# One copy of the normalised block by ScalarE as the source of both halves, three resident row blocks, and loops written out

## What was changed

For blocks 1 to 3, ScalarE copies each turned tile once from PSUM into a new buffer `whole` (`whole_x`), and both halves and `gate_x` read that buffer; TensorE's next turn waits for this copy and no longer for the low half. GpSimd adds halves for block 0 alone. `hidden` keeps three blocks of rows, and block 3 takes the place of block 0, which GpSimd clears and gathers in the second pass. Two stages of the weights move to `whole`, and the seventh piece now goes where the fourth was. The hardware loops are written out in full, and the increments `register_wait_ends`, which stood behind waits on register values, are gone.

```diff
+SLOTS = 3
...
-        hidden = sb("hidden", [P, T // P, D])
+        hidden = sb("hidden", [P, SLOTS * TT, D])
...
+        whole = sb("whole", [P, KC, BT])
...
+        def row(b, j):
+            return (b % SLOTS) * TT + j
...
-        ffn_stage = [chan[:, 2:4, :], prod[:, 0:2, :]]
-        ffn_stage += [hidden[:, t:t + 2, :] for t in range(2 * TT, 4 * TT, 2)]
-        ffn_stage += [prod[:, 0:2, :]]
+        ffn_stage = [chan[:, 2:4, :], whole[:, 0:2, :], whole[:, 2:4, :]]
+        ffn_stage += [hidden[:, t:t + 2, :] for t in range(2 * TT, 3 * TT, 2)]
+        ffn_stage += [prod[:, 0:2, :], hidden[:, 2 * TT:2 * TT + 2, :]]
...
                 if n == 6:
-                    sp.wait_ge(ffn_lo_dve, 2)
+                    sp.wait_ge(ffn_lo_dve, 4)
                 sp.dma_start(ffn_stage[n], w_ffn[:, piece(n)]).then_inc(ffn_in[n], 16)
-            with sp.Fori(0, T // P) as t:
+            for t in range(T // P):
                 sp.wait_ge(finished, t + 1)
-                sp.dma_start(out[t], hidden[:, t, :]).then_inc(stored, 16)
+                sp.dma_start(out[t], hidden[:, t % (SLOTS * TT), :]).then_inc(stored, 16)
...
             def turn_1(b, j):
-                if j >= 2 and not (isinstance(b, int) and b == 0):
-                    pe.wait_ge(x1_lo_ready, TT * b + j - 1)
+                if j >= 2 and not (b == 0):
+                    pe.wait_ge(x1_copied, TT * (b - 1) + j - 1)
...
             def high_1(b, j):
-                high_x(b, j, turn_1_bank(b, j), x1_turned, x1_buffers(b)[0], x1_hi_ready)
+                if b == 0:
+                    high_x(b, j, turn_1_bank(b, j), x1_turned, x2_hi, x1_hi_ready)
+                else:
+                    tok = slice(j * P, (j + 1) * P)
+                    act.wait_ge(x1_copied, TT * (b - 1) + j + 1)
+                    act.activation(xg_hi[:, 0:KC, tok], whole[:, :, tok], ACT.Copy).then_inc(x1_hi_ready, 1)
+
+            def whole_x(b, j):
+                if b == 1 and j == 0:
+                    act.wait_ge(ffn_lo_dve, 3)
+                elif j == 0:
+                    act.wait_ge(gated, KC * b)
+                act.wait_ge(x1_turned, TT * b + j + 1)
+                act.activation(whole[:, :, j * P:(j + 1) * P],
+                               turn[j % 2][:, :].rearrange("p (c t) -> p c t", c=KC),
+                               ACT.Copy).then_inc(x1_copied, 1)
...
             gate_tanh(0, 5)
+            whole_x(1, 0)
+            whole_x(1, 1)
             high_1(1, 0)
             high_1(1, 1)
             decays(0, 1)
             gate_tanh(0, 6)
+            whole_x(1, 2)
+            whole_x(1, 3)
             high_1(1, 2)
             high_1(1, 3)
...
-            with act.Fori(0, NB - 2) as i:
+            for i in range(NB - 2):
                 gates(i + 1, True)
                 experts(i, True)
-                for j in range(TT):
+                for j in range(0, TT, 2):
+                    whole_x(i + 2, j)
+                    whole_x(i + 2, j + 1)
                     high_1(i + 2, j)
+                    high_1(i + 2, j + 1)
...
             def low_1(b, j):
-                low_x(b, j, turn_1_bank(b, j), *x1_buffers(b), x1_hi_ready, x1_lo_ready)
+                if b == 0:
+                    low_x(b, j, turn_1_bank(b, j), x2_hi, x2_lo, x1_hi_ready, x1_lo_ready)
+                else:
+                    tok = slice(j * P, (j + 1) * P)
+                    dve.wait_ge(x1_hi_ready, TT * b + j + 1)
+                    dve.tensor_tensor(xg_lo[:, 0:KC, tok], whole[:, :, tok],
+                                      xg_hi[:, 0:KC, tok].bitcast(F32), ALU.subtract)\
+                        .then_inc(x1_lo_ready, 1)
...
             def gate_x(b, c):
-                dve.wait_ge(x1_ready, KC * b + c + 1)
+                if b == 0:
+                    dve.wait_ge(x1_ready, c + 1)
+                else:
+                    dve.wait_ge(x1_copied, TT * b)
+                    dve.wait_ge(scan_turned, TT * b)
                 dve.wait_ge(tanh_done, 2 * KC * b + 2 * c + 1)
-                dve.scalar_tensor_tensor(chan[:, c, :], mix[:, c, :], 1.0, chan[:, c, :],
+                dve.scalar_tensor_tensor(chan[:, c, :], mix[:, c, :], 1.0,
+                                         (whole if b else chan)[:, c, :],
                                          ALU.add, ALU.mult).then_inc(gated, 1)
...
-            dve.wait_ge(ffn_lo_pool, FW // PIECE - FFN_DVE)
-            dve.memset(hidden[:, 3 * TT:4 * TT, :], 0.0).then_inc(zeroed, 1)
             for c in range(KC):
                 recur(0, c)
...
             def gates(b):
                 inverse_std(b - 1, moments2, rstd2, stats2_done, rstd2_ready, 2 * (b - 1))
-                for c in range(KC):
-                    whole_x(b, c)
...
-            pool.wait_ge(ffn_lo_dve, FFN_DVE - 1)
+            pool.wait_ge(ffn_lo_dve, FFN_DVE)
+            pool.wait_ge(ffn_lo_pool, FW // PIECE - FFN_DVE)
             pool.memset(hidden[:, 2 * TT:3 * TT, :], 0.0).then_inc(pool_set, 1)
             pool.wait_ge(pool_set, 7)
             gather_text(2)
-            pool.wait_ge(zeroed, 4 + NB * BT // SEQ)
-            gather_text(3)
-            with pool.Fori(0, NB - 2) as i:
+            for i in range(NB - 2):
                 split_latents(i + 2, i)
                 gates(i + 1)
+                if i == 1:
+                    pool.wait_ge(stored, 16 * TT)
+                    pool.memset(hidden[:, 0:TT, :], 0.0).then_inc(pool_set, 1)
+                    pool.wait_ge(pool_set, 8)
+                    gather_text(3)
                 experts(i, True)
```

More of the change, by code:

```diff
@@ L131, in tower_program @@
         ffn_in = [sem(f"ffn_in{n}") for n in range(7)]
-        wait_carrier = sem("wait_carrier")
         latents_in, text_in = sem("latents_in"), sem("text_in")
@@ L201, in tower_program @@
         x1_ready = sem("x1_ready")
+        x1_copied = sem("x1_copied")
         rstd1_ready = sem("rstd1_ready")
@@ L220, in tower_program @@
         win_stage = [decay[:, 0:2, :], decay[:, 2:4, :], mix[:, 0:2, :], mix[:, 2:4, :]]
-        ffn_stage = [chan[:, 2:4, :], prod[:, 0:2, :]]
-        ffn_stage += [hidden[:, t:t + 2, :] for t in range(2 * TT, 4 * TT, 2)]
-        ffn_stage += [prod[:, 0:2, :]]
+        ffn_stage = [chan[:, 2:4, :], whole[:, 0:2, :], whole[:, 2:4, :]]
+        ffn_stage += [hidden[:, t:t + 2, :] for t in range(2 * TT, 3 * TT, 2)]
+        ffn_stage += [prod[:, 0:2, :], hidden[:, 2 * TT:2 * TT + 2, :]]
         ffn_stage = [s.rearrange("p c t -> p (c t)") for s in ffn_stage]
         def x1_buffers(b):
-            return (x2_hi, x2_lo) if isinstance(b, int) and b == 0 else (xg_hi, xg_lo)
+            return (x2_hi, x2_lo) if b == 0 else (xg_hi, xg_lo)
         def turn_1_bank(b, j):
-            return rows[j - 2] if isinstance(b, int) and b == 0 and j >= 2 else turn[j % 2]
+            return rows[j - 2] if b == 0 and j >= 2 else turn[j % 2]
         def win_raw(m):
@@ L243, in gu @@
             return w[:, at:at + P]
-        def register_wait_ends(eng):
-            eng.sem_inc(wait_carrier, 1)
         block = ctx.enter_context(nc.Block())
@@ L297, in project @@
             def project(b, j):
-                pe.wait_ge(latent_T_ready, j // 2 + 1 if isinstance(b, int) and b == 0 else b + 2)
+                pe.wait_ge(latent_T_ready, j // 2 + 1 if b == 0 else b + 2)
                 for t in (j, j + 1):
@@ L350, in gate @@
                 x_hi, x_lo = x1_buffers(b)
-                if isinstance(b, int) and b == 0:
+                if b == 0:
                     pe.wait_ge(win_hi_ready, m + 1)
@@ L358, in gate @@
                     pe.wait_ge(tanh_done, 2 * KC * b + m - 3)
-                elif not (isinstance(b, int) and b == 0):
+                elif not (b == 0):
                     pe.wait_ge(tanh_done, 2 * KC * (b - 1) + m + 5)
@@ L431, in experts @@
                 pe.wait_ge(logits_copied, b + 1)
-                register_wait_ends(pe)
                 for j in range(TT):
@@ L560, in _ @@
             pe.wait_ge(select_ready, 1)
-            with pe.Fori(0, NB - 2) as i:
+            for i in range(NB - 2):
                 gates(i + 1, True)
@@ L584, in high_1 @@
             def high_1(b, j):
-                high_x(b, j, turn_1_bank(b, j), x1_turned, x1_buffers(b)[0], x1_hi_ready)
+                if b == 0:
[3 more added lines that the diff above has]
+                    act.wait_ge(x1_copied, TT * (b - 1) + j + 1)
+                    act.activation(xg_hi[:, 0:KC, tok], whole[:, :, tok], ACT.Copy)                        .then_inc(x1_hi_ready, 1)
+            def whole_x(b, j):
[7 more added lines that the diff above has]
+                               ACT.Copy).then_inc(x1_copied, 1)
             def high_2(b, j):
@@ L600, in gate_tanh @@
             def gate_tanh(b, m):
-                if not (isinstance(b, int) and b == 0):
+                if not (b == 0):
                     act.wait_ge(scanned, KC * (b - 1) + m // 2 + 1)
@@ L767, in statistics @@
```

(35 more changed lines are left out.)

## The program it belongs to

```python
h = where(text, tok_emb[ids], codebook[ids - 8000] @ proj_w.T)      # 64 -> 512 for image ids

x = layernorm(h)                                                    # no scale, no bias
gates = einsum('bse,fe->bsf', x, W_in)                              # 512 -> 1024
gate_x, gate_a = sigmoid(gates[..., :512]), sigmoid(gates[..., 512:])
log_a = -8.0 * gate_a * tile(softplus(a_param), 4)
a = exp(log_a)
b = sqrt(1.0 - exp(2.0 * log_a)) * gate_x * x
h = h + scan(h_t = a_t * h_{t-1} + b_t)

x = layernorm(h)
w = top-2 of softmax(x @ G) over 8 experts
out = sum over experts of w_e * down_e(silu(gate_e(x)) * up_e(x)) + LoRA terms
return h + out
```

## The kernel as it stood

| what | before |
|---|---|
| device time, median of 3 runs | 345.76 us (345.29 to 346.6) |
| the profiled execution, span | 344.6 us |
| TensorE matmul busy | 309.6 us (90%) |
| VectorE busy | 229.9 us (67%) |
| ScalarE busy | 129.7 us (38%) |
| GpSimd busy | 124.9 us (36%) |
| chain that ended last, by engine | PE 65%, DVE 16%, issue 7%, POOL 5%, DMA 1% |

### Its profile

One profiled execution on the slowest core, in us unless ns is written; L12 is line 12 of the kernel. 1 busy time (PEld: TensorE's weight loads), 2 busy tenths in 40 slices (PEclk: granted clock), 3 DMA queues, 4 the chain that ended last, 5 costly groups with the idle time before them and its releaser, 6 DMA issues.

```text
span 344.6 us, 4309 instructions
## 1 busy us (share of the span) xinstructions
PE 309.6 (90%) x1446; PEld 244.2 (71%) x1446; DVE 229.9 (67%) x422; ACT 129.7 (38%) x201; POOL 124.9 (36%) x107
## 2 busy tenths in 40 slices
PE   0577976979799999999799999998899999999996
PEld 0356754858578778888578778886777777877784
DVE  5576889896978996306978995368445997364231
ACT  5133953851471731222572631214365421112210
POOL 6788869857600354002600352008000451001220
PEclk9999898999999999999999999999999999999999
DMA  3275520022000001100000001100000001100002
GB/s 111 82 265 176 201 62 1 7 77 79 0 3 0 0 2 61 61 0 0 0 0 0 0 0 61 63 1 0 0 3 0 0 2 61 61 3 0 0 30 91
DMA packets 6591, 13.47 MB, mean 39 GB/s; under 512 B 1738, under 2 KB 2073, under 8 KB 6576
## 3 DMA queue, kind: packets, MB, share of 16 engines
q1 hardware_dynamic: 4352, 10.05, 8.1%
q0 software_dynamic: 1792, 2.91, 3.1%
q10 hardware_dynamic: 432, 0.33, 0.3%
HBM read 10.90 MB, written 4.19 MB: 44 GB/s over the span
## 4 chain that ended last, share of the span: by engine, by line
PE 65%; DVE 16%; issue 7%; POOL 5%; DMA 1%; ACT 0%; DVEq 0%; POOLq 0%
PE ring L281 14%; PE ring L283 13%; PE ring L282 13%; PE rows L281 5%; PE rows L283 5%; PE rows L282 5%; DVE chan L837 3%; DVE normed L796 3%; PE turn L312 2%; PE ring L404 2%; POOL hidden L1173 2%; POOL rstd L1203 2%; DVE chan L854 1%; PE turn L343 1%; DVE ffn_lo L959 1%
## 5 line engine op out<-in xcount | busy, mean ns | idle before, releaser
L1226 POOL TENSOR_TENSOR xg_lo<-prod,xg_hi 128x512 fp32r<-128x512 f32 x20 | 33.8, 1696 | 85.8 <-ACT xg_hi L652 85.8
L281 PE MATMUL ring<-x_hi,ffn_hi 128*128 128x512 f32 x144 | 58.5, 406 | 0.0
L283 PE MATMUL ring<-x_hi,ffn_lo 128*128 128x512 f32 x144 | 56.3, 391 | 0.0
L282 PE MATMUL ring<-x_lo,ffn_hi 128*128 128x512 f32 x144 | 56.2, 391 | 0.0
L281 PE MATMUL ring<-xg_hi,win_hi 128*128 128x512 f32 (+1 forms) x108 | 41.0, 380 | 0.0
L1200 POOL TENSOR_SCALAR rstd<-moments 128x4 f32<-128x4 f32 (+1 forms) x9 | 2.4, 264 | 104.7 <-DVE moments L773 104.6
L283 PE MATMUL ring<-xg_hi,win_lo 128*128 128x512 f32 (+1 forms) x108 | 39.6, 367 | 0.0
L282 PE MATMUL ring<-xg_lo,win_hi 128*128 128x512 f32 (+1 forms) x108 | 39.6, 366 | 0.0
L281 PEld LDWEIGHTS ring<-x_hi,ffn_hi 128*128 128x128 f32 x144 | 27.0, 188 | 8.2 <-issue 2.9
L796 DVE TENSOR_SCALAR normed<-hidden,moments,rstd 128x512 f32<-128x512 f32 (+1 forms) x32 | 26.2, 839 | 9.0 <-POOL rstd L1203 8.7
L281 PE MATMUL rows<-ffn_hi,xg_hi 128*128 128x512 f32 x80 | 32.2, 403 | 0.0
(11 more groups left out here) (147 smaller groups left out, 624.5 us busy)
## 6 DMA issues: line engine op xcount, KB each, us to landing
out<-hidden SPq DMA_DIRECT2D x16, 256.0 KB, 2.0
hidden<-w_ffn SPq DMA_DIRECT2D x4, 512.0 KB, 5.8
decay<-w_in SPq DMA_DIRECT2D x2, 512.0 KB, 4.7
mix<-w_in SPq DMA_DIRECT2D x2, 512.0 KB, 6.8
prod<-w_ffn SPq DMA_DIRECT2D x2, 512.0 KB, 3.6
chan<-w_ffn SPq DMA_DIRECT2D x1, 512.0 KB, 3.7
chan<-proj ACTq DMA_DIRECT2D x1, 256.0 KB, 4.8
latents<-codebook,image_idx POOLq DMA_INDIRECT x16, 2.6
```

The costliest lines, as they stand in the source:

```text
L281: pe.matmul(acc, w_hi, x_hi, start=first, stop=False)
L282: pe.matmul(acc, w_hi, x_lo, start=False, stop=False)
L283: return pe.matmul(acc, w_lo, x_hi, start=False, stop=last)
L1226: pool.tensor_tensor(xg_lo[:, c, :], prod[:, c % 3, :], xg_hi[:, c, :].bitcast(F32), ALU.subtract)\
```

## Timing with the edit

The kernel now needs 0.62% more time.

| | before | after |
|---|---|---|
| device time, median of 6 runs | 345.52 us (344.97 to 346.6) | 347.92 us (347.66 to 348.99) |
| span of the profiled execution | 344.6 us | 345.8 us |
| VectorE busy | 229.9 us | 217.3 us |
| ScalarE busy | 129.7 us | 132.4 us |
| GpSimd busy | 124.9 us | 106.8 us |

The changed kernel takes 1.0062 times as long, with a 95% interval of 1.004 to 1.0084: about 2.1 us slower by the ratio and 2.4 us by the medians, although VectorE and GpSimd together are busy for 31 us less. The two profiled executions lie only 1.2 us apart. The six executions of the changed kernel had spans of 345.8 to 347.2 us, median 346.1; thirteen more of the kernel before, which ran beside the experiments, had 343.0 to 346.2 us, median 343.6. So the profile before is one of its slower executions, and the profile after the fastest of its kernel.

What follows compares the result with a forecast made beforehand. TensorE, busy 90% of the span, was taken as the bound, so only closing its gaps pays. Gates -5.2, setup +6 and pass ends +3 gave about +4 us: 349.6 us, range 345 to 354.

Steps and rivals of the forecast that it cites:

- late weight piece in setup: Setup: the seventh weight piece's load waits for the fourth low half; 6 us of delay left at the recurrence's end.
- longer pass ends: End of each loop pass: one more copy and a high half ahead of the last tile cost about 1.5 us, twice.
- closed gaps in the gates: Gates of blocks 1 to 3: without GpSimd's additions TensorE's waits close, gaining 2.2, 0.8 and 2.2 us, 5.2 in all.
- ScalarE's next tanh: Setup: ScalarE's first tanh after the seventh weight piece, expected 12 us late because that piece arrives near 59.3 us.
- VectorE's clearing of rows ahead of the recurrence: Setup: this clearing is gone, counted with ScalarE's and TensorE's slack in reducing the 12 us delay to 6.

## Review

### Why the prediction held, and where its sum was off

The prediction said slower: 349.6 us, range 345 to 354, as a late weight piece in setup and longer pass ends would outweigh the closed gaps in the gates. Measured were 347.92 us, 1.0062 times the time before (1.004 to 1.0084). Direction and range held, but the sum lacked a term and its parts were off by up to 2 us. That it came out near is in part luck, as these errors did not all point the same way.

**The main cause of the slowdown is the seventh weight piece in setup.** Its stage moved to a buffer that is free only after VectorE's fourth low half, so its load was issued at 54.19 us in place of 43.64, and ScalarE, which copies the pieces in list order, stood still for 14.91 us. With the staging put back and all else as changed, the kernel took 340.74 us, 7.2 us less than the changed kernel and 0.987 times the kernel before (0.9842 to 0.9898). Without this one wait the change would have been faster. The medians tell it in steps: about 345.6 us before, 343.25 with the loops written out, 336.95 with GpSimd's additions gone as well, 340.74 for the change with the piece early, 347.92 for the change as it was made. The step from 336.95 to 340.74 lies between kernels that differ in several things, among them the pass ends and the late rows of block 3 that are told below.

The prediction put ScalarE's next tanh 12 us late, and 6 us of that left at the end of the recurrence. The traces show 10.2 us for the tanh and +5.2 us at the transposes of block 0's scan. This nearness is partly luck, for the 5.2 us is a difference of two things. Against the kernel with the piece early the transposes came 8.6 us later (82.64 against 74.04), and that kernel was itself 3.4 us ahead of the kernel before. Two parts can be named for the 3.4 us, and no run separates them. VectorE's clearing of rows ahead of the recurrence was foreseen; it took 1.76 us before. Another 1.9 us were there already at block 1's first projection (37.07 against 38.97 with the piece early; 37.19 in the changed kernel) and were not foreseen. There the difference is mostly TensorE's granted clock: 0.67 from 33.8 to 39.0 us before, which lies between its two levels (1.2 and 2.4 GHz), and 1.00, the upper level, with the change. The two rows, first before and then after:

```profile
33.80:39.00 5.20, 5.11 (x17) 3.94 (x18) 4.59 (x9) 4.42 (x6) 4.98 (x4) 0.67 0.94 381
...
33.80:39.00 5.20, 5.17 (x24) 4.18 (x25) 5.13 (x10) 4.58 (x6) 5.04 (x4) 1.00 0.91 369
```

The twelve matmuls that lead to that projection took 4.42 us before and 2.81 with the change. In the changed kernel a stretch at 0.63 lay at 22.0 to 26.6 us instead, where TensorE before, at 1.00, was busy for 3.29 of the 4.60 us. All three profiled kernels with the setup of the change, its piece early or late, showed the new place, and all three with the old setup the old one; why it moved is open.

**The gates: right mechanism, gain somewhat undersized.** The claim was that GpSimd's additions held VectorE and so TensorE, and that 2.2 us in each of blocks 1 and 3 and 0.8 in block 2 would come back, 5.2 in all. In the traces blocks 1 to 3 gained 2.9, 2.7 and 3.2 us. Of this 1.7 us were lost again behind the gates of block 2, as block 3's rows came late there (VectorE waited 1.79 us for them, and TensorE 1.21 us for VectorE): 7.1 us net, with 1.0 net in block 2, near the 0.8 that was forecast. With loops written out, taking the additions away brought 6.3 us of time (343.25 to 336.95). Beside each other, GpSimd's four additions took 5.82 us and the four VectorE instructions, two normalisations and two gate products, 6.40; alone those took 2.29. The Trainium skill, "SBUF — State Buffer", section "Who interferes with whom", says that VectorE, in a mode with two ports or with two inputs in SBUF beside a GpSimd instruction that reads SBUF, contends with GpSimd for a shared pair of ports, and that the second to issue is blocked until the first has finished. The traces agree in that each of the four VectorE instructions then takes about 1.6 us, near the 1.46 of one addition; in which mode the normalisations ran no run shows. The gap that the profile shows as idle (2.26 us) was too small a measure of the gain: part of the rest is the written-out loops, 0.2 to 0.4 us in each block, and eight transposes in one run take 1.03 us, where before two runs of four, with a wait between, took 0.61 to 0.66 each.

**Pass ends: right, size near.** 3 us were expected for both, from one more copy in the last tile's chain and from the third tile's high half behind the fourth tile's copy. The traces show 1.7 us each, 3.4 in all. With the copies made tile by tile the gap fell from 1.70 to 0.65 us at each end and the time by 1.9 us, to 346.03. So the order was the larger part; the 0.65 us that stay are about the length of one copy, 0.60.

**The step that failed: written-out loops had no term.** The sum gave nothing for the loops and for the increments behind register waits. Alone in the kernel before, they brought 2.4 us (343.25 us, ratio 0.9934, 0.991 to 0.9957). With such a term the forecast of about +4 us would have been about +1.4, and +2.4 by the medians was measured; terms of this size cannot be told from the errors of the others in one sum.

What stays open: why the stretch at the lower clock moved in setup, and which of the two, the loops or the increments, gave the 2.4 us; they were not tried apart. Taking the late gather of block 3 out of the changed kernel was not tried either; its price is read from the waits alone.

### What to carry to other kernels

When a change gives buffers new homes, follow each load that now waits for a later reader, through the in-order list of the engine that uses it: one late piece held ScalarE for 14.91 us and cost more (7.2 us) than the main idea of the change gained (6.3 us). Where GpSimd and VectorE work on the same stretch, price GpSimd's work by what VectorE loses there, not by GpSimd's own slack. When a copy is put between a producer and its users, keep each tile's copy and its use together in the list; two copies first and then two uses cost 1.05 us at each pass end.

### What the hardware showed beyond that

- GpSimd's clearing of 128x2048 floats only writes, yet two VectorE normalisations beside it were slow as well: 2.46 us (at 166.99), in each of the three profiled kernels that have this clearing, against 1.00 us without it (at 91.18).
- While ScalarE stood still, TensorE ran out of work and idled for 6.63 us, from 55.35 to 61.98 us. Afterwards its granted clock was low: 0.58 over 60.0 to 69.0 us in the changed kernel, nearer the lower of its two levels (1.2 and 2.4 GHz) than the upper, against 1.00 in the same stretch with the piece staged early. Four transposes took 1.11 us at 61.98, and 0.65 us at 48.91, ahead of that idle time. How much of the late piece's price is the clock was not separated.
